# Column groups for the landmark values, and one copy moved to ScalarE in the neighbourhood attention

### What does this kernel compute?

```python
# neighbourhood attention: softmax over the 49 neighbours, then the weighted values
attn = jax.nn.softmax(logits, axis=-1).reshape(n, N_HEADS, h, w, KSIZE, KSIZE)
o = jnp.einsum('nghwab,nghwabe->nghwe', attn, v_nb)
return o @ w_out
...
# Nystrom attention: 128 landmarks attend over all 2304 tokens of an image
attn3 = jax.nn.softmax(jnp.einsum('bhmd,bhnd->bhmn', q_l, k), -1)
out = attn1 @ _moore_penrose_pinv(attn2) @ (attn3 @ v)
```

### What was edited?

In the landmark values the product of block blk writes to partitions (blk % 4) * 32 onwards, so that four partial sums stand in the four quarters of 128 partitions. The copy of the sum takes all 128 partitions, and in place of the transpose a matmul with `fold`, a 128x32 matrix of four stacked 32x32 identities, turns and adds the four quarters. `fold` is made once on VectorE.
In the neighbourhood attention the copy of the fourth pair's transposed probabilities is made by ScalarE, after the first pair's exponentials of the next tile; the semaphore `copied` becomes `copied_v` and `copied_a`.

```diff
--- before.py
+++ after.py
@@ -461,7 +461,7 @@
         cleared, bad_landed, hot_made, hot_stored = sem("cleared"), sem("bad_landed"), sem("hot_made"), sem("hot_stored")
         cols_set, bad_made, bad_set = sem("cols_set"), sem("bad_made"), sem("bad_set")
         qk_done, max_done, exp_done = sem("qk_done"), sem("max_done"), sem("exp_done")
-        tr_done, copied, pv_done = sem("tr_done"), sem("copied"), sem("pv_done")
+        tr_done, copied_v, copied_a, pv_done = sem("tr_done"), sem("copied_v"), sem("copied_a"), sem("pv_done")
         inv_done, widened, spread_done, half_normed, normed = sem("inv_done"), sem("widened"), sem("spread_done"), sem("half_normed"), sem("normed")
         proj_done, added = sem("proj_done"), sem("added")
         S_BANK, T_BANK, O_BANK, OB = 0, PAIRS, PAIRS + 2, 2
@@ -491,6 +491,16 @@
             if isinstance(i, int) and i == TR - 1:
                 return None
             return i + 1, (m - SPT) // PAIRS, (m - SPT) % PAIRS
+
+        def wait_copied(eng, i, c, p):
+
+            if p < 0:
+                c, p = c - 1, p + PAIRS
+            t = TC * i + c
+            if p == PAIRS - 1:
+                wait(eng, copied_a, t + 1)
+            else:
+                wait(eng, copied_v, (PAIRS - 1) * t + p + 1)
 
         def rows(eng):
 
@@ -602,7 +612,7 @@
 
                 def transpose(i, c, p):
                     n = SPT * i + PAIRS * c + p
-                    wait(pe, copied, n - 1)
+                    wait_copied(pe, i, c, p - 2)
                     for e in range(2):
                         pe.wait_ge(exp_done, 2 * n + e + 1)
                         for ck in range(NCK):
@@ -615,7 +625,8 @@
                     if half == 0:
                         pe.wait_ge(vx_landed[c], 16 * NLOAD * (i + 1))
                         wait(pe, added, t - OB + 1)
-                    pe.wait_ge(copied, PAIRS * t + 2 * half + 2)
+                    for p in (2 * half, 2 * half + 1):
+                        wait_copied(pe, i, c, p)
                     for ck in range(NCK):
                         for e in range(HC):
                             h = HC * half + e
@@ -691,7 +702,7 @@
                     n = SPT * i + PAIRS * c + p
                     dve.wait_ge(tr_done, n + 1)
                     wait(dve, pv_done, HALVES * (TC * i + c) + p // 2 - 1)
-                    nc.vector.tensor_copy(probs_t[:, p // 2, p % 2, :], banks[0:KC, T_BANK + p % 2, 0:2 * NCK * QT]).then_inc(copied, 1)
+                    nc.vector.tensor_copy(probs_t[:, p // 2, p % 2, :], banks[0:KC, T_BANK + p % 2, 0:2 * NCK * QT]).then_inc(copied_v, 1)
 
                 def invert(i, c):
                     t = TC * i + c
@@ -724,7 +735,8 @@
                         for p in range(PAIRS):
                             if p == 0 and (x := tile_before(i, c)):
                                 invert(*x)
-                            copy(i, c, p)
+                            if p < PAIRS - 1:
+                                copy(i, c, p)
                             if (x := after(i, c, p, PAIRS - 1)):
                                 max_of(*x)
                             if p == 1 and (x := tile_before(i, c)):
@@ -749,6 +761,12 @@
                         nc.scalar.activation(probs[:, p % 2, e, :], banks[0:QT, S_BANK + p, e * KEYS:(e + 1) * KEYS], ACT.Exp,
                                              bias=neg_max[:, c, h:h + 1], accum_out=sums[:, c, h:h + 1]).then_inc(exp_done, 1)
 
+                def copy_last(i, c):
+                    t = TC * i + c
+                    act.wait_ge(tr_done, PAIRS * (t + 1))
+                    wait(act, pv_done, HALVES * t)
+                    nc.scalar.copy(probs_t[:, 1, 1, :], banks[0:KC, T_BANK + 1, 0:2 * NCK * QT]).then_inc(copied_a, 1)
+
                 act.wait_ge(bad_landed, 16 * (1 + TC))
                 nc.scalar.copy(bad[HOT0:, :, :], col_bad[HOT0:, :, :]).then_inc(cols_set, 1)
                 act.wait_ge(cols_set, 1)
@@ -758,6 +776,9 @@
                     for c in range(TC):
                         for p in range(PAIRS):
                             exp(i, c, p)
+                            if p == 0 and (x := tile_before(i, c)):
+                                copy_last(*x)
+                copy_last(TR - 1, TC - 1)
 
 
 
@@ -1293,7 +1314,9 @@
         inv = sb("inv", [P, 2])
         probs_t = sb("probs_t", [P, 2, GRP])
         v_w = sb("v_w", [P, 2, TB, DH])
-        o_t = sb("o_t", [DH, LM])
+        NQ = P // DH
+        o_t = sb("o_t", [P, LM])
+        fold = sb("fold", [P, DH])
 
         b3 = k.q_l[:, :, :].rearrange("p n (j e) -> p (n j) e", e=DH)
         flip = sb("flip", [P, P])
@@ -1307,6 +1330,7 @@
         exp_done, tr_done, copied_v, copied_a = sem("exp_done"), sem("tr_done"), sem("copied_v"), sem("copied_a")
         pv_done, inv_step, b3_ready = sem("pv_done"), sem("inv_step"), sem("b3_ready")
         v_staged, ot_ready, turned = sem("v_staged"), sem("ot_ready"), sem("turned")
+        fold_ready = sem("fold_ready")
         w_done, flip_done, flipped = sem("w_done"), sem("flip_done"), sem("flipped")
         conv_done, conv_v, conv_a = sem("conv_done"), sem("conv_v"), sem("conv_a")
 
@@ -1391,18 +1415,22 @@
                         wait(pe, b3_ready, HC * n + h - 1)
                     wait_copied(pe, HC * n + h, c)
                     for t in range(GT):
-                        last = nc.tensor.matmul(banks[0:DH, O_BANK + h % 2, 0:LM], v_w[:, h % 2, c * GT + t, :],
+                        blk = c * GT + t
+                        q = blk % NQ
+                        last = nc.tensor.matmul(banks[q * DH:(q + 1) * DH, O_BANK + h % 2, 0:LM], v_w[:, h % 2, blk, :],
                                                 probs_t[:, c % 2, t * P:(t + 1) * P],
-                                                start=(c == 0 and t == 0), stop=(c == NS - 1 and t == GT - 1))
+                                                start=(blk < NQ), stop=(blk >= TB - NQ))
                     last.then_inc(pv_done, 1)
 
                 def turn(n, h):
 
                     wait_apart(pe, k.spare, (ot_ready, HC * n + h + 1))
-                    nc.tensor.transpose(banks[:, O_BANK + h % 2, LM:LM + DH], o_t[:, :], k.ident[0:DH, 0:DH]).then_inc(turned, 1)
+                    nc.tensor.matmul(banks[:, O_BANK + h % 2, LM:LM + DH], o_t[:, :], fold[:, :],
+                                     start=True, stop=True).then_inc(turned, 1)
 
                 for c in range(NS):
                     scores(0, 0, c)
+                pe.wait_ge(fold_ready, 1)
                 for n in groups(pe):
                     for h in range(HC):
                         for c in range(NS):
@@ -1470,7 +1498,7 @@
                     m = HC * n + h
                     dve.wait_ge(pv_done, NS * (m + 1))
                     wait(dve, turned, m)
-                    nc.vector.tensor_copy(o_t[:, :], banks[0:DH, O_BANK + h % 2, 0:LM]).then_inc(ot_ready, 1)
+                    nc.vector.tensor_copy(o_t[:, :], banks[:, O_BANK + h % 2, 0:LM]).then_inc(ot_ready, 1)
 
                 def invert_sum(n, h):
                     m = HC * n + h
@@ -1492,6 +1520,8 @@
                 dve.wait_ge(zero_ready, 1)
                 for c in range(NS):
                     read_scores(0, 0, c)
+                nc.vector.tensor_reduce(fold[:, :], k.ident[:, :].rearrange("p (q e) -> p e q", e=DH),
+                                        axis=AX.X, op=ALU.add).then_inc(fold_ready, 1)
                 for n in groups(dve):
                     for h in range(HC):
                         for c in range(NS):
```

### What did one profiled run look like?

How to read it: one execution, slowest core, us unless ns; L and a number is a source line. 1 busy time by engine, 2 the same in 40 slices (tenths; PEclk the granted TensorE clock), 3 DMA queues, 4 the chain that set the end, 5 groups by cost and what they waited for, 6 DMA issues and landing times. The chain is left out here.

```text
span 1544.6 us, 31841 instructions
## 1 busy us (share of the span) xinstructions
PE 1392.2 (90%) x10300; PEld 1233.1 (80%) x10300; DVE 1015.6 (66%) x2319; ACT 726.4 (47%) x1920; POOL 368.9 (24%) x522
## 2 busy tenths in 40 slices
PE   3991999999799779999999899997599999999998
PEld 3991777676589569967777699996299999999998
DVE  4651999999789654456651388887256666666664
ACT  3551777777455335444442266663133333333332
POOL 1002222222212164012200245553103222222110
PEclk8995999999889879999999999999799999999999
DMA  6688787787111046025510000000210100200000
GB/s 205 237 313 261 233 269 250 254 263 251 58 55 49 24 163 168 0 74 118 115 30 1 4 1 1 1 0 1 55 56 1 55 11 31 67 10 0 4 29 31
DMA packets 100544, 144.80 MB, mean 94 GB/s; under 512 B 15194, under 2 KB 86170, under 8 KB 98914
## 3 DMA queue, kind: packets, MB, share of 16 engines
q1 hardware_dynamic: 88546, 105.64, 20.8%
q0 software_dynamic: 11904, 37.97, 9.3%
HBM read 97.71 MB, written 44.48 MB: 92 GB/s over the span
## 5 line engine op out<-in xcount | busy, mean ns | idle before, releaser
L2116 ACT ACTIVATE moe_hid<-banks,moe_b 128x384 f32<-128x384 f32 x192 | 111.8, 582 | 268.4 <-PE banks L121 268.4
L749 ACT ACTIVATE na_probs<-banks,na_neg_max 96x252 f32<-96x252 f32 x384 | 176.0, 461 | 81.0 <-DVE na_neg_max L686 70.7
L2157 DVE CAST moe_hid_hi<-moe_hid 128x384 fp32r<-128x384 f32 x192 | 106.5, 555 | 150.4 <-ACT moe_hid L2116 148.8
L686 DVE TENSOR_REDUCE na_neg_max<-banks 96x2 f32<-96x504 f32 x192 | 128.3, 669 | 24.1 <-PE banks L598 24.1
L119 PE MATMUL banks<-moe_y_hi,moe_w_hi 128*128 128x384 f32 x384 | 132.3, 345 | 12.1 <-DVE moe_w_lo L2181 12.0
L2159 DVE TENSOR_TENSOR moe_hid_lo<-moe_hid,moe_hid_hi 128x384 fp32r<-128x384 f32 x192 | 129.4, 674 | 6.7
L119 PE MATMUL banks<-moe_hid_hi,moe_w_hi 128*128 128x384 f32 x384 | 130.2, 339 | 0.0
L120 PE MATMUL banks<-moe_y_lo,moe_w_hi 128*128 128x384 f32 x384 | 129.9, 338 | 0.0
L121 PE MATMUL banks<-moe_y_hi,moe_w_lo 128*128 128x384 f32 x384 | 129.8, 338 | 0.0
L121 PE MATMUL banks<-moe_hid_hi,moe_w_lo 128*128 128x384 f32 x384 | 129.1, 336 | 0.0
L120 PE MATMUL banks<-moe_hid_lo,moe_w_hi 128*128 128x384 f32 x384 | 129.1, 336 | 0.0
(11 more groups left out here) (297 smaller groups left out, 3441.9 us busy)
## 6 DMA issues: line engine op xcount, KB each, us to landing
na_k_w<-k_parts SPq DMA_DIRECT2D x24, 672.0 KB, 7.4
k_w<-k_parts POOLq DMA_DIRECT2D x48, 288.0 KB, 7.7
na_v_w<-v_pad SPq DMA_DIRECT2D x96, 126.0 KB
q_parts<-qkv_qk SPq DMA_DIRECT2D x24, 384.0 KB, 3.3
k_parts<-qkv_qk SPq DMA_DIRECT2D x24, 384.0 KB, 3.8
na_q_w<-q_parts SPq DMA_DIRECT2D x24, 384.0 KB, 6.7
moe_raw_w<-in_w SPq DMA_DIRECT2D x8, 1024.0 KB
na_k_w<-k_parts POOLq DMA_DIRECT2D x12, 672.0 KB, 6.1
```

The source lines that it names most:

```text
L686: nc.vector.tensor_reduce(neg_max[:, c, 2 * p:2 * p + 2], banks[0:QT, S_BANK + p, 0:2 * KEYS].rearrange("p (e m) -> p e m", e=2), axis=AX. ...
L749: nc.scalar.activation(probs[:, p % 2, e, :], banks[0:QT, S_BANK + p, e * KEYS:(e + 1) * KEYS], ACT.Exp, bias=neg_max[:, c, h:h + 1], accu ...
L2116: nc.scalar.activation(hid[:, m % RAW, :], banks[:, H_BANK + m % 2, 0:GRP], ACT.Gelu, bias=b1[:, n, m:m + 1]).then_inc(h_act, 1)
L2157: nc.vector.tensor_copy(hid_hi[:, m % RING, :], hid[:, m % RAW, :]).then_inc(hid_hi_ready, 1)
```

### How long did it take before?

| what | before |
| --- | --- |
| time, median of 3 (lowest to highest) | 1543.52 us (1542.22 to 1550.79) |
| the profiled execution: its time, its span | 1546.11 us, 1544.6 us |
| TensorE busy (share of the span) | 1392.2 us (90%) |
| VectorE busy | 1015.6 us (66%) |
| ScalarE busy | 726.4 us (47%) |
| GpSimd busy | 368.9 us (24%) |
| mean granted TensorE clock | 0.953 |

### What was predicted before the run?

TensorE was taken to set the pace in the landmark values and VectorE in the neighbourhood attention; 1543.5 less 30 and 12 us gave about 1502 us, range 1485 to 1520.

### What happened to the run time?

Change in run time: -2.3%.

| what | before | after |
| --- | --- | --- |
| time, median (lowest to highest) | 1545.01 us (1542.22 to 1550.79) | 1510.81 us (1507.03 to 1513.75) |
| ratio after to before, 95% interval | | 0.9766 [0.9734, 0.9798] |
| the profiled execution: time, span | 1546.11 us, 1544.6 us | 1513.73 us, 1512.2 us |
| TensorE busy | 1392.2 us (90%) | 1357.2 us (90%) |
| VectorE busy | 1015.6 us (66%) | 995.8 us (66%) |

A forecast was written before the change was run, and what follows sets the result against it.

The forecast's parts named there:

- A chunk's products take 0.34 to 0.43 us instead of 0.77: Landmark values: three column groups with two records each run beside each other, saving about 0.38 us a chunk.
- 36 us come in on TensorE: Landmark values: the saving per chunk over 16 heads of six chunks, all on the engine that sets the pace.
- 30 us remain: Landmark values: gain counted after score products wait for VectorE's double buffer and folding costs about 0.1 us a head more.
- The term of 12 us: Neighbourhood attention: gain counted from moving one copy to ScalarE, out of 22 us saved on VectorE over 48 tiles.
- the reason given for the loss: Neighbourhood attention: TensorE idles only 15 of 245 us and ScalarE's copy precedes exponentials, so 12 of 22 us count.
- No other stage changes: Outside the landmark values and the neighbourhood attention, no stage was expected to change.
- The ways to end slower: ScalarE's late fourth copy costs 0.5 us a tile, 24 us; landmark column groups do not overlap; near 1555 us, slower 0.03.
- the late copy alone: Neighbourhood attention: ScalarE copies late, behind two exponentials, costing 24 us; with the landmark gain kept, 1537 us.
- the copy's term: Neighbourhood attention: the 12 us counted for moving the fourth copy from VectorE to ScalarE.

### Why was the prediction right, and which of its terms were off?

The main cause of the measured 34 us is that three value products in different column groups of TensorE run at once in the landmark stage, on the engine that had no idle time there. Alone this part brought 29 us (1518.92 us against 1547.3). With the products of a chunk put back into one column group, and all else of the change kept, the kernel took 1540.6 us and nothing of the landmark gain was left. The other part of the change, one of VectorE's four copies a tile given to ScalarE, brought about 8 us.

- **A chunk's products take 0.34 to 0.43 us instead of 0.77.** Right: 0.35. The estimate came from another stage of the same kernel, where sixteen records in four groups held TensorE for 0.47 us. Scaled plainly to two records a group and 128 columns instead of 96 that gives 0.31, so the stated range held an allowance that was not worked out. That each group's two records stand one behind the other in the instruction order did not hinder the overlap: the first records of the three products started within 13 ns of each other. The Trainium skill, TensorE: Matmul & The Clock Gate, section "Measured speedup vs the span model", lists 2.38 times for three column groups with 512 moving columns; here, with 128 columns and the start of the next block counted in, it is 0.77 / 0.35 = 2.2, which is near it.
- **36 us come in on TensorE, part is given back where score products wait for a double buffer, 30 us remain.** Right in the mechanism and the sum, but the sum met the measurement partly by luck, since two terms were off and cancelled. A chunk saved 0.42 us and not 0.38, so that 96 chunks would give 40 us; the stage gained 29.4, so 11 were given back and not 6. With four score banks instead of two the stage gained 6.5 us more, and a chunk with scores saved its full 0.43 us; the other 4 or 5 us are attributed only to 1 us for the folding product. The Trainium skill, TensorEngine Tiling (Array Packing), section "PSUM Bottleneck", says that tiling speeds up TensorE but not the reading of PSUM, which may become the next limit; the trace agrees in that the weight loads of the score products waited 10.1 us in 85 for VectorE's reads. With two banks more and the same reads by VectorE, most of these waits went, so it was the number of banks more than VectorE's speed that bound here. The folding product was put at 0.1 us a head over the transpose; it holds TensorE for 0.25 us (704.06 to 704.31 in the trace after) against 0.18 for the transpose (719.96 to 720.14 in the trace before), about 1 us over sixteen heads, too little to matter.
- **Taking one copy in four from VectorE saves 0.46 us a tile, 22 us in all, of which 12 are left.** The first half was right to the hundredth: undisturbed tiles went from 5.27 to 4.81 us. The term of 12 us was probably sized too high: the copy alone brought 8 us (0.9949, interval 4 to 12 us), and 5 in the pair of traces. And the reason given for the loss failed. I had put it down to TensorE, busy for 230 of 245 us, and to ScalarE having the copy in line ahead of exponentials. With three quarters of the query and key loads left out from the third row on, the same engines in the same order took 4.8 us for nearly every tile, the stage was 16.9 us shorter with the copy moved than without, and the kernel took 1501.47 us. TensorE's busy share before, 94%, was no limit: over one and the same stretch of 190 us with short loads its busy time was 81 ns a matmul record without the moved copy (181.90 us, 2238 records) and 78 with it (189.72 us, 2435 records), so a part of what shows as busy was waiting. What took the gain was the loads: a row of tiles now leaves about 2 us less for them, the DMA engines are busy for 0.80 of the middle of the stage (0.79 before), and one or two tiles of most rows wait for values, keys or the residual's rows (12.3 us of such waits of TensorE's matmuls, 5.2 before).
- **No other stage changes.** Their code does not, but some 3 us were lost right behind the landmark values: sixteen unchanged products took 6.68 us instead of 3.76, at a granted TensorE clock that stood at its lower level for some 10 us instead of 3. All three profiles of kernels with both parts of the change show the long stretch, and none of the five others does (with the landmark part alone the sixteen products took 4.07 us). What makes it long is open.
- **The ways to end slower** did not come: the copy on ScalarE delayed no tile where loads were short, and the groups did overlap. The two ends given for them, 1555 us for both and 1537 for the late copy alone, do not fit each other: the first takes off the 12 us of the copy, the second does not, and by the same sum it would be about 1525.

The forecast of 1502 us was 9 us too low: about 4 us from the copy's term, 3 from the slow matmuls behind the landmark stage, 1.5 from the median of the kernel before, which one more run moved from 1543.5 to 1545.0. The runs of either kernel spread over 7 to 9 us, so that this account is no finer than the noise.

### What carries over to other kernels?

Where products with narrow outputs follow each other on a TensorE without idle time, put neighbours into different column groups and sum the partial results afterwards: a folding product in place of a transpose cost 0.07 us a head here, and the order (neighbours in different groups: by block, not by chunk) is what makes the gain. Before crediting an engine's saved time, look at the loads over the same stretch: this stage, with its DMA engines busy for 0.79, gave back more than half of the 22 us that VectorE saved where the next loads had to have landed, though only 5.2 us of waits for loads showed before. The quick test is to cut the loads and see whether the long tiles go.

### What did the runs show of the hardware?

- Three float32 products of 128x32 weights and 128 moving columns took 0.84 us from first start to last end in one column group and 0.42 us in three. In one group each record from the third on started 0.109 us after the one before; in three, the records of the three products started within 13 ns. The loading of their weights, likewise one record after another in one group, fell from 0.57 to 0.15 us in the records.
- TensorE that showed busy for 230 of 245 us could still take a tile in 4.81 us instead of 5.27 with the same instructions. A busy share of 94% was not a limit; at 4.81 us a tile without late loads it showed 189.72 of 190.
- The neighbourhood attention with one and the same code took 239.1, 241.0, 242.4 and 245.8 us in four executions; the long tiles fell on other rows in each and went up to 8.0 us.
- The granted TensorE clock was 0.99 to 1.00 in both stages before and after, and took no part in their gain. Right behind the landmark values it stood at the lower of its two levels (1.2 GHz) for some 10 us in the kernel after and for 3 in the kernel before, and sixteen float32 products of 32 moving columns (32 records) took 6.68 against 3.76 us.
